# Two more dense tiles a layer, with masks expanded once and loaded in the later layers

**Trace summary.** One profiled execution on the slowest core, in us unless ns is written; L12 is line 12 of the kernel. 1 busy time (PEld: TensorE's weight loads), 2 busy tenths in 40 slices (PEclk: granted clock), 3 DMA queues, 4 the chain that ended last, 5 costly groups with the idle time before them and its releaser, 6 DMA issues. The chain is left out here.

```text
span 5539.7 us, 58681 instructions
## 1 busy us (share of the span) xinstructions
PE 2525.9 (46%) x14051; PEld 1757.5 (32%) x14293; DVE 3459.0 (62%) x9207; ACT 2493.4 (45%) x5163; POOL 3356.7 (61%) x3463
## 2 busy tenths in 40 slices
PE   3333332077888845767776486778830000000000
PEld 1111111056666633545555265555620000000000
DVE  5888888187888849989999576767731121221212
ACT  6666664066776736666666265556620000000000
POOL 0000000777777767777777676677767777777776
PEclk7666666578889976888878588888865555555555
DMA  8888884533333343333333433233332222222222
GB/s 342 328 330 331 326 328 168 138 73 75 78 78 80 81 101 70 72 73 73 76 74 74 99 79 70 69 75 82 78 64 59 58 59 59 59 60 59 60 61 55
DMA packets 286343, 633.56 MB, mean 114 GB/s; under 512 B 86759, under 2 KB 210923, under 8 KB 277876
## 3 DMA queue, kind: packets, MB, share of 16 engines
q0 software_dynamic: 113792, 248.98, 20.5%
q1 hardware_dynamic: 126196, 334.82, 17.0%
q10 hardware_dynamic: 46088, 46.68, 2.4%
HBM read 556.35 MB, written 73.86 MB: 114 GB/s over the span
## 5 line engine op out<-in xcount | busy, mean ns | idle before, releaser
L879 POOL DMA_INDIRECT region<-table,region x1991 | 1953.9, 981 | 615.6 <-issue 604.3
L929 POOL DMA_INDIRECT region<-table,region x1073 | 1022.0, 952 | 328.8 <-issue 326.6
L1256 PE MATMUL banks<-region,eq_or_turned 128*128 128x128 f32 x7168 | 1087.1, 308 | 244.3 <-ACT eq_or_turned L1118 121.1
L1256 PEld LDWEIGHTS banks<-region,eq_or_turned 128*128 128x128 f32 x7168 | 977.2, 216 | 374.6 <-ACT eq_or_turned L1118 236.8
L1695 DVE TENSOR_REDUCE agg<-region 128x128 f32<-128x2176 f32 (+15 forms) x64 | 265.6, 4150 | 1154.1 <-DMA region<-table,region 1154.1
L1118 ACT ACTIVATE eq_or_turned<-banks 128x512 f32<-128x512 f32 x896 | 502.6, 592 | 529.6 <-PE banks L1244 527.1
L1610 DVE CUSTOM_DVE_ANT_0 region<-banks,region 128x512 f32<-128x512 f32 x896 | 611.6, 683 | 159.3 <-ACT region L1089 157.2
L852 POOL DMA_INDIRECT sorted_records<-region,rank_u x64 | 63.8, 997 | 988.8 <-DVE rank_u L1460 969.6
L1089 ACT ACTIVATE region<-banks 128x512 f32<-128x512 f32 x896 | 531.2, 597 | 259.5 <-PE banks L1229 254.1
L1157 ACT ACTIVATE region<-row 128x128 f32<-128x128 f32 x64 | 19.8, 309 | 1394.8 <-DMA row<-kept 1394.8
L1244 PE MATMUL banks<-ident,region 128*128 128x128 f32 x3584 | 563.6, 298 | 24.8 <-DVE region L1634 23.8
(11 more groups left out here) (181 smaller groups left out, 3270.2 us busy)
## 6 DMA issues: line engine op xcount, KB each, us to landing
region<-adj SPq DMA_DIRECT2D x64, 4096.0 KB, 12.7
region<-table,region POOLq DMA_INDIRECT x3064, 2.6
kept<-new ACTq DMA_DIRECT2D x192, 130.0 KB
row<-kept SPq DMA_DIRECT2D x192, 130.0 KB, 2.2
codes<-row ACTq DMA_DIRECT2D x64, 256.0 KB, 7.4
region<-table SPq DMA_DIRECT2D x3, 4224.0 KB, 20.8
row<-sorted_records SPq DMA_DIRECT2D x64, 129.0 KB
region<-kept SPq DMA_DIRECT2D x92, 65.0 KB
```

The lines of the kernel that those rows point to most:

```text
L879: nc.gpsimd.indirect_dma_start(gath[x_.g][:, k, :], None, table[x_.l], bass.IndirectOffsetOnAxis(idx_all[:, x_.n, k:k + 1], 0)).then_inc(g ...
L929: nc.gpsimd.indirect_dma_start(gath_last[n % 2][:, k, :], None, table[3], bass.IndirectOffsetOnAxis(idx_all[:, n, k:k + 1], 0)).then_inc(g ...
L1256: last = nc.tensor.matmul(acc_ps, w_eT[:, q % 2, j * P:(j + 1) * P], w_h[:, 4 * c + j, 0:F], start=(c == 0 and j == 0), stop=(c == QUADS - ...
```

**Old kernel.**

- median of three runs: 5543.21 us (5537.56 to 5543.58)
- the profiled execution: 5542.03 us, span 5539.7 us
- feature loads that begin layers 1 and 3: start at 1069.7 and 3111.0 us
- TensorE's matmuls of layer 1: in the 50 us stretches from 1100 to 2050 us, about 900 us, 45 us for each of 20 tiles
- DVE (VectorE) busy: 3459.0 us, 62%
- POOL (GpSimd) busy: 3356.7 us, 61%
- PE (TensorE) busy: 2525.9 us, 46%
- ACT (ScalarE) busy: 2493.4 us, 45%
- HBM read, written: 556.35 MB, 73.86 MB

**Reference program.**

```python
h = relu(layernorm(x)); x = x + elu(softmax_j(mask(leaky(s_i + t_j))) @ (h @ W0))           # layer 1
h = relu(layernorm(x)); x = x + elu(hW + L * threshold(softmax_j(mask(leaky(s_i + t_j)))) @ hW)  # layer 2, hW = h @ W1
h = relu(layernorm(x)); x = x + softmax_j(mask(leaky(s_i + t_j))) @ h                        # layer 3
h = relu(layernorm(x)); x = x + max_over_neighbours(h)                                       # last layer
# s, t: inner products of the row's features with the two halves of an attention vector
# mask: where adj[i, j] == 0 the score is -1e9 or lower
```

**Change tried.** Dense tiles go from 20, 16, 20 to 22, 18, 22. The expanded masks become bf16 in a ring of six (three f32 before). The first layer expands them from 16-bit halves of the codes and also stores each to DRAM; layers 2 and 3 load them and neither gather codes nor expand. The sums of a dense tile are copied out of PSUM by ScalarE two slots after its last product, and VectorE reads the copy; before, VectorE read PSUM itself at the tile's input slot and the next tile's products waited for that. In the third layer the store of a finished row is issued at slot offsets 9 and 6 in place of 12 and 9.

```diff
-    ND = (20, 16, 20)
+    ND = (22, 18, 22)
...
+    takes_in = [{quad_slot(l, a, 15) + 2: a for a in range(ND[l])} for l in range(3)]
...
+    RING = 6
...
+    masks = nc.dram_tensor("masks", [CHUNKS * ND[0] * P, GRP], BF16).ap()
...
-        ring = place(AT_RING, 3 * GRP).rearrange("p (r n) -> p r n", r=3)
-        ring_high = place(AT_RING, 3 * GRP).bitcast(BF16).rearrange("p (r n h) -> p r n h", r=3, h=2)[:, :, :, 1]
+        ring = place(AT_RING, RING * GRP // 2).bitcast(BF16).rearrange("p (r n) -> p r n", r=RING)
         code_rows = place(AT_CODES, 2 * GRP).bitcast(I32).rearrange("p (o n) -> p o n", o=2)
+        code_halves = place(AT_CODES, 2 * GRP).bitcast(U16).rearrange("p (o n h) -> p o n h", o=2, h=2)
...
+                def keep_mask(n):
+
+                    sp.wait_ge(hidden, n + 1)
+                    sp.dma_start(rows_of(masks, n), ring[:, n % RING, :]).then_inc(mask_out[n % RING], 16)
+
+                def load_mask(x_, c):
+
+                    n = CHUNKS * x_.d + c
+                    sp.wait_ge(z_ready, n + 1 - RING)
+                    sp.dma_start(ring[:, n % RING, :], rows_of(masks, CHUNKS * x_.a + c)).then_inc(mask_in[n % RING], 16)
...
+                        if l == 1:
+                            for r in range(RING):
+                                sp.wait_ge(mask_out[r], 16 * len(range(r, CHUNKS * ND[0], RING)))
+                        for c in range(RING):
+                            load_mask(Wide(l, 0), c)
...
+                        for n in banked(l, k):
+                            if l == 0:
+                                keep_mask(n)
+                            elif n + RING < CHUNKS * ND[l]:
+                                load_mask(Wide(l, (n + RING) // CHUNKS), (n + RING) % CHUNKS)
...
-                    code_at = {0: 0}
-                    for a in range(1, ND[l]):
+                    code_at = {0: 0} if l == 0 else {}
+                    for a in range(1, ND[l] if l == 0 else 0):
                         code_at[a] = max(a - 1, -(-(chunk_slot(l, CHUNKS * (a - 1) - 1) - 2) // SLOTS_A_UNIT) if a > 1 else 0)
...
+                def take_sums(x_):
+
+                    act.wait_ge(w_multiplied, QUADS * (x_.d + 1))
+                    if x_.d:
+                        before = Wide(x_.l, x_.a - 1) if x_.a else Wide(x_.l - 1, ND[x_.l - 1] - 1)
+                        act.wait_ge(x_new, before.x + 1)
+                    nc.scalar.activation(z[:, WIDE, :], acc_ps, ACT.Copy).then_inc(taken, 1)
+
                 def slot(l, k):
 
                     steep(l, k)
+                    if k in takes_in[l]:
+                        take_sums(Wide(l, takes_in[l][k]))
...
-                    for x_ in (row_at(l, k, 12), wide_at(l, k, 9)):
+                    for x_ in (row_at(l, k, 12), wide_at(l, k, 9)) if l < 2 else (row_at(l, k, 9), wide_at(l, k, 6)):
                         if x_:
                             keep_row(x_)
...
-                        pe.wait_ge(hidden, n + 1)
+                        if l == 0:
+                            pe.wait_ge(hidden, n + 1)
+                        else:
+                            pe.wait_ge(mask_in[n % RING], 16 * len(range(CHUNKS * ND[0] + (n - CHUNKS * ND[0]) % RING, n + 1, RING)))
                         at_least(pe, scored, n + 1 - BANKS)
                         pe.wait_ge(w_t_in, 32 * (l + 1))
-                        nc.tensor.matmul(z_ps[n % BANKS], hide_w[:], ring_high[:, n % 3, :], start=True, stop=False)
...
+                        nc.tensor.matmul(z_ps[n % BANKS], hide_w[:], ring[:, n % RING, :], start=True, stop=False)
...
-                            pe.wait_ge(sums_read, x_.d)
+                            pe.wait_ge(taken, x_.d)
...
-                at_least(dve, z_ready, n - 2)
-                to, words = ring[:, n % 3, :], code_rows[:, d % 2, :]
-                if c < PLANES - 1:
-                    last = nc.vector.tensor_scalar(to.bitcast(I32), words, 21 - c, 0x40000000, ALU.logical_shift_left, ALU.bitwise_and)
+                at_least(dve, z_ready, n + 1 - RING)
+                at_least(dve, mask_out[n % RING], 16 * (n // RING))
+                to = ring[:, n % RING, :]
+                low, high = code_halves[:, d % 2, :, 0], code_halves[:, d % 2, :, 1]
+                if c < 6:
+                    last = nc.vector.tensor_scalar(to.bitcast(U16), low, 5 - c, 0x4000, ALU.logical_shift_left, ALU.bitwise_and)
+                elif c == 6:
+                    last = nc.vector.tensor_scalar(to.bitcast(U16), low, 1, 0x4000, ALU.logical_shift_right, ALU.bitwise_and)
+                elif c < PLANES - 1:
+                    last = nc.vector.tensor_scalar(to.bitcast(U16), high, 21 - c, 0x4000, ALU.logical_shift_left, ALU.bitwise_and)
                 else:
-                    last = nc.vector.tensor_scalar(to, words, 0.0, 2.0, ALU.is_ge, ALU.mult)
+                    last = nc.vector.tensor_scalar(to, code_rows[:, d % 2, :], 0.0, 2.0, ALU.is_ge, ALU.mult)
                 last.then_inc(hidden, 1)
...
-                    ahead = n + 3
-                    if ahead < CHUNKS * D0[l + 1]:
+                    ahead = n + RING - 1
+                    if ahead < CHUNKS * D0[1]:
...
-                dve.wait_ge(w_multiplied, QUADS * (x_.d + 1))
-                elu_input(x_, acc_ps, wide_factor(x_))
-                if x_.l != 2:
-                    nc.vector.sem_inc(sums_read, 1)
+                dve.wait_ge(taken, x_.d + 1)
+                elu_input(x_, z[:, WIDE, :], wide_factor(x_))
...
-                    residual(done, acc_ps, wide_factor(done))
-                    if l == 2:
-                        nc.vector.sem_inc(sums_read, 1)
...
-                    for c in range(3):
-                        hide(D0[l], c)
+                    for c in range(RING - 1 if l == 0 else 0):
+                        hide(0, c)
```

More of the change, by code:

```diff
@@ L133, in build @@
     BANKS = 3
+    RING = 6
+    assert ND[0] >= max(ND)
     def banked(l, k):
@@ L375, in build @@
         idx_first, idx_rest, row_in, own_in, g_in = sem("idx_first"), sem("idx_rest"), sems("row_in", 3), sems("own_in", 3), sems("g_in", 3)
-        g_last, x_new, sums_read = sems("g_last"), sem("x_new"), sem("sums_read")
+        g_last, x_new, taken = sems("g_last"), sem("x_new"), sem("taken")
         row_last, own_last, agg_last, x_last = sems("row_last"), sem("own_last"), sems("agg_last"), sem("x_last")
@@ L398, in build @@
         w_set, w_split, w_t_out, w_t_in = sem("w_set"), sem("w_split"), sem("w_t_out"), sem("w_t_in")
+        mask_out, mask_in = sems("mask_out", RING), sems("mask_in", RING)
         code_in, hidden, z_ready, relu_ready, scored = sems("code_in"), sem("hidden"), sem("z_ready"), sem("relu_ready"), sem("scored")
@@ L909, in _ @@
                         gather(x_, range(FIRST, x_.cap))
-                        for a in range(ND[l]):
+                        for a in code_at:
                             if code_at[a] == u:
-                                if a == 0 and l == 0:
+                                if a == 0:
                                     pool.wait_ge(idx_rest, 32)
@@ L1673, in slot @@
                 if done:
-                    residual(done, acc_ps, wide_factor(done))
-                    if l == 2:
-                        nc.vector.sem_inc(sums_read, 1)
+                    residual(done, z[:, WIDE, :], wide_factor(done))
                 for x_ in (row_at(l, k, 11), wide_at(l, k, 8)):
```

**Predicted.** GpSimd was taken to set most of the pace in the three graph layers, with the other engines close behind. Layer gains of 0, 65 and 65 us from 5543 gave 5413 us; predicted 5415 us, range 5360 to 5480.

**Effect.** The edit saved 1.8% of the run time.

The kernel after takes 5440.48 us (median of four runs, 5439.6 to 5445.36) against 5541.92 us (5537.56 to 5543.58) for the kernel before: a ratio of 0.982, 95% interval 0.9804 to 0.9835, or 101 us. The profiled execution took 5439.7 us, its span is 5438.0 us.

A forecast was written before the change was run, and what follows sets the result against it.

The forecast's parts named there:

- fewer gathers, less time: Three graph layers: GpSimd issues 34, 54 and 56 fewer transfers at 1.28 us, 185 us if it alone set the end.
- Layer 1: First graph layer: dense work grows by a tenth on TensorE 87% busy; no gain, between 25 us won and 40 lost.
- Layer 2: Second graph layer: VectorE is relieved and GpSimd's 69 us should nearly all come, 65 us won.
- Relief of VectorE: Layers two and three: VectorE loses 576 expansions of 454 ns, 262 us; two more dense tiles cost 22 us a layer.
- Layer 3: Third graph layer: 72 us of transfers and 52.7 us of code waits go, TensorE nearly full at the end; 65 us won.
- waits for codes: Third graph layer: code gathers held by the mask expansion; the layer loses 52.7 us of these waits.
- TensorE that would be nearly full: Third graph layer: TensorE has room, 33.33 of 50 us in the middle, but 22 tiles need it nearly full at the end.
- The rival that was named: Dense chain, not GpSimd, sets layers one and three: 45 us lost in each, end at 5568 us; slower: 0.07.
- A count misread: Middle of the third layer: GpSimd drops to 33 transfers in 50 us, held by code gathers waiting for the mask expansion.
- Sums by ScalarE: Third graph layer: TensorE's waits of 77.6 us for the sums shrink.
- Mask traffic: Mask transfers, 46 MB written and 84 MB read, ride on queues with room.

**Why the prediction held in direction and range, and missed in its parts.**

**The whole.** 5415 us with 5360 to 5480 was forecast, 5440.48 us was measured; 128 us were to be won and 101 were. The sign and the range hold, but the parts that make the sum are not the ones forecast.

**The main cause.** The time comes from masks that are expanded once, in layer 1, and loaded in layers 2 and 3. Alone, with the dense tiles left at 20, 16, 20, they brought the kernel from 5550.43 to 5403.21 us, 0.9734 of the kernel before. With only the 36 code gathers of GpSimd put back the ratio was 0.9815, with only the 576 expansions of VectorE 0.9817: each is worth about 45 of the 147 us. About 55 us are left. In layer 3 they match GpSimd's waits for the expansions ahead of its code gathers, 52.7 us; in layer 2, where these waits were 22.0 us, nothing is left over. So that part is argued and stays open.

**The step that failed: fewer gathers, less time.** The prediction counted 34, 54 and 56 transfers less at 1.28 us and let nearly all of them count in layers 2 and 3, where 74 of the 110 are neighbour gathers of the moved tiles, 95 us. The unit price was right: 36 transfers put back cost 46 us by the sum and about 45 by the clock. But the moved tiles gave nothing. From 20, 16, 20 to 22, 18, 22 tiles, all else equal, the ratio went from 0.9717 to 0.982, 57 us the wrong way. That the total still came near is in part luck, as two errors offset each other: the masks gave 147 us, more than was counted for them, and the moved tiles took 57 us instead of giving. GpSimd was nearly full, and yet taking work from it by giving more to the others turned its issue time into waits for them.

**Layer 1: no gain forecast, 25 won to 40 lost; 32.5 us lost.** The size is in the bounds, but the reason was not named. The prediction saw dense work that grows by a tenth on a TensorE that is 87% busy. What cost the time is the order: at 22 tiles four pairs of dense tiles follow each other after 7 or 8 slots and not 12, the second tile's row has to wait for the scatter of the first's from the same buffer, and GpSimd issues that scatter only behind a row of gathers. VectorE stood 13.6, 17.5, 14.8 and 14.8 us at them, and GpSimd then 10.9, 16.3, 11.0 and 11.5 us for VectorE, 49.7 us; with 22 tiles the layer is 49.4 us longer than with 20. With only those four scatters issued one gathered tile earlier the kernel took 5391.97 us (0.9724 of the kernel before) and layer 1 942.4 us in place of 997.2, with the same dense work. So the dense work is not what made layer 1 longer. It may still be what keeps the gain away: 34 transfers less are worth 43 us, and layer 1 is then only 5 us shorter than with 20 tiles.

**Layer 2: 65 us forecast, 41.2 measured.** Masks alone gave 50 us: with the expansions put back 33 us of them are gone, with the code gathers put back 18. Relief of VectorE was rightly counted as needed there. The two moved tiles took 14.5 us back, while GpSimd's waits for ScalarE's row products went from 14.5 to 77.6 us in all. Which part of the order causes these waits was not run.

**Layer 3: 65 us forecast, 92.5 measured.** Masks alone gave 84 us. The prediction listed 56 transfers, 72 us, and 52.7 us of waits for codes, and then cut the sum to 65 for a TensorE that would be nearly full. The code gathers (20, 26 us) and the waits are near the 84 us that the masks gave; what failed is the rest: the 36 neighbour gathers, 46 us, brought 6.8. That TensorE would be nearly full held: it is busy 49.42 of 50 us in one stretch. The chain of work that ended last changes engine here. From 3130 to 3900 us it was GpSimd's issues and the gaps between them throughout with the masks alone:

```profile
by line: POOL region L905 68.7%; issue 23.9%; POOL table L898 7.3%; POOLq L897 0.1%
```

and after the whole change it is TensorE's products for 77% (39.4 + 16.1 + 11.5 + 9.8), with 2.6% of gathers. With everything but the moved tiles it is already TensorE's products for 58%, so the two engines are close to each other there, and this is a reading of the traces and not a test. VectorE also waits for a scatter at four places of layer 3, 9.7 to 11.9 us each, as in layer 1; what this costs was not run.

**The rival that was named: the dense chain sets layers 1 and 3, 45 us lost in each.** In layer 3 it did not come, the layer is 92.5 us shorter; but TensorE's products now make up most of its chain, and the moved tiles gained next to nothing. In layer 1 the loss came near it, 32.5 us, for the other reason told above.

**A count misread.** The prediction says that GpSimd drops to 33 transfers in the middle of layer 3. The row that it names, 3500 to 3550 us, has 35 instructions and 33.17 us of busy time; of the next two stretches each has 33 instructions. The argument is the same.

**Sums by ScalarE: waits of 77.6 us to shrink.** These are TensorE's waits in layer 3 for VectorE to read the sums. With the masks alone they were already down to 27.6 us. With ScalarE taking the sums in addition the kernel took 5394.91 us in place of 5403.21, 8 us less, and the profiles have it in layer 1 and not in layer 3.

**Mask traffic: on queues with room.** This held as far as the traces show. The hardware-driven queue of SyncE went from 334.82 to 464.52 MB. The profiles have no landing times for the gathers of the three graph layers. But with the masks alone VectorE waited 90.8 us in 39 waits for these gathers, against 88.4 us in 32 before, and a gather's issue did not get longer (972 ns in the mean after the whole change, 981 before). The Trainium skill, "DMA: Bandwidth & Descriptors", "Issuing engines are not separate DMA queues", states that transfers of all issuing engines run on the same 16 DMA engines and interleave. At DMA shares of 0.44 to 0.50 by layer with the masks (0.33 to 0.35 before) those waits show next to no delay from it.

**What to carry to other kernels.**

In this kernel, when the full engine got back work that no other engine lost, 36 code gathers, the time rose by their issue time; when work was moved from it to engines in lockstep with it, the time did not fall at all. So ask first for the new order, not for the sum of busy times. A change of counts in a fixed schedule moves distances: list the distance between two uses of each single buffer before and after, and look at the shortest, not the mean, here 7 slots in place of 12. A drop of all engines in the same stretch of a window table, with two waits that name each other, is the sign of it, and moving a few issues can be worth more than the tiles: four scatters moved gave about 50 us here.

**What was not expected of the hardware.**

GpSimd's issue of an indirect gather is not of one length. In the last layer, where VectorE is mostly idle, it takes 952 ns in the median and 953 in the mean; in layer 2 of the kernel before, with VectorE busy 87%, the median is 952 but the mean 1004 ns and the longest 1501 ns. With the expansions taken out the mean in layer 2 is 992 ns (median 955, on another chip), and with them put back 1007 ns (median 952). Fifteen ns on some 700 gathers is 10 us, by estimate part of the 33 us that the expansions cost there. The Trainium skill, "SBUF — State Buffer", "SBUF: two separate sides", states that VectorE and GpSimd share one pair of ports; a VectorE instruction in a two-port mode, or with two inputs in SBUF against a GpSimd instruction that reads SBUF, and the GpSimd instruction exclude each other, and the one that starts first holds the pair for its whole instruction. By that rule some issues would be held up and most not, and the trace agrees, with a nearly unchanged median and a long tail; no run here shows which VectorE instructions do it, or that the ports are the cause.

A GpSimd that is full by count looks 76% busy: 38 to 40 issues in 50 us, 38.1 us busy, with 0.30 us between them.
